# Macaron block: the wait before the second expert rows' loads, and the order in which expert rows are added

### Which function is being tuned?

```python
# H, F, E, TOP_K = 128, 512, 8, 2
def ffn(x):                                    # x: (2048, 128)
    probs = softmax(x @ gate_w.T)
    topw, sel = top_k(probs, 2); topw /= topw.sum(-1)
    combine = (one_hot(sel, E) * topw[..., None]).sum(1)
    gate, up = split(einsum('th,efh->etf', x, gate_up_w), F)
    hact = up * gelu(gate)
    return einsum('eth,te->th', einsum('etf,ehf->eth', hact, down_w), combine)

x = x + 0.5 * ffn(layernorm(x))
x = x + mamba(layernorm(x))                    # projections, conv of 4 taps, scan over 256 steps, 16 states
x = x + 0.5 * ffn(layernorm(x))
```

### What was edited?

The last tile with rows is counted as well (`tile_end` of the last expert beside its `base`), and the loads of the second rows wait for that number of tiles instead of all 39. SyncE waits for all scatters of the last layer at the end, and VectorE for those of the first layer before the scan. First rows are added piece by piece between second rows. `output_constant()` (which makes `out_c`) comes behind the first two pieces, and the twelve matmuls of `keep_clock` become ten ahead of the wait for `out_c` and four behind the router products, without a wait for the first piece.

```diff
+LEAST_TILES = T * TOPK // P
...
-                sp.wait_ge(lo_known, l + 1)
-                counts = [sp.value_load(lo_count[0:1, r:r + 1], min_val=16 * (l * PER_SLOT[r] + 1),
-                                        max_val=16 * (l + 1) * PER_SLOT[r]) for r in range(RING)]
-                for r in range(RING):
-                    sp.wait_ge(scattered[r], counts[r])
-                sp.sem_inc(lo_landed, 1)
-                sp.wait_ge(lo_landed, l + 1)
+                sp.wait_ge(rows_known, l + 1)
+
+                def rows_of(k):
+
+                    least = [len(range(r, LEAST_TILES, RING)) if k else 1 for r in range(RING)]
+                    counts = [sp.value_load(row_count[0:1, k, r:r + 1], min_val=16 * (l * PER_SLOT[r] + least[r]),
+                                            max_val=16 * (l + 1) * PER_SLOT[r]) for r in range(RING)]
+                    for r in range(RING):
+                        sp.wait_ge(scattered[r], counts[r])
+                    sp.sem_inc(rows_landed, 1)
+                    sp.wait_ge(rows_landed, TOPK * l + k + 1)
+
+                rows_of(0)
                 sp.dma_start(lo_rows, y_rows[:, 0]).then_inc(lo_loaded, 16)
-                for r in range(RING):
-                    sp.wait_ge(scattered[r], 16 * (l + 1) * PER_SLOT[r])
+                rows_of(1)
...
+            for r in range(RING):
+                sp.wait_ge(scattered[r], 16 * 2 * PER_SLOT[r])
             sp.wait_ge(stored, 16 * len(PIECES[1]))
...
                 setup()
+                keep_clock(10)
                 pe.wait_ge(setup_copied, 3)
...
-                pe.wait_ge(x_moved, 1)
-                keep_clock(12)
+                keep_clock(4)
                 turn_group(1, 0)
...
-            def count_lo_tiles(l):
-
-                chain(dve.tensor_scalar(below[:, 0:NT], consts[:, K_TILE:K_TILE + NT], base[:, E - 1:E], None, ALU.is_lt))
-                chain(dve.tensor_reduce(lo_tiles[:], below[:].rearrange("p (m r) -> p r m", r=RING), AX.X, ALU.add))
+            def count_tiles(l):
+
+                for k, end in enumerate((base, tile_end)):
+                    i = dve.tensor_scalar(below[:, k, 0:NT], consts[:, K_TILE:K_TILE + NT], end[:, E - 1:E], None, ALU.is_lt)
+                chain(i)
+                chain(dve.tensor_reduce(tiles_in[:], below[:].rearrange("p k (m r) -> p k r m", r=RING), AX.X, ALU.add))
...
-            def add_lo(l):
-
+            def add_lo(l, i):
+
+                g, a, b = PIECES[l][i]
                 dve.wait_ge(half_w_ready, l + 1)
                 dve.wait_ge(lo_loaded, 16 * (l + 1))
-                for c in range(C):
+                for c in range(g * GC + a, g * GC + b):
...
-                add_lo(0)
-                output_constant()
+                add_lo(0, 0)
+                add_lo(0, 1)
                 add_hi(0, 0)
                 add_hi(0, 1)
+                output_constant()
                 moved_statistics(1)
+                add_lo(0, 2)
+                normalise(1, 0)
                 add_hi(0, 2)
-                normalise(1, 0)
+                add_lo(0, 3)
                 moved_statistics(2)
                 add_hi(0, 3)
                 normalise(1, 1)
+                add_lo(0, 4)
                 moved_statistics(3)
                 add_hi(0, 4)
                 normalise(1, 2)
...
+                for r in range(RING):
+                    dve.wait_ge(scattered[r], 16 * PER_SLOT[r])
                 dve.wait_ge(dg_ready, 1)
...
-            add_lo(1)
+            add_lo(1, 0)
             for i in range(len(PIECES[1])):
+                if i + 1 < len(PIECES[1]):
+                    add_lo(1, i + 1)
                 add_hi(1, i)
```

More of the change, by code:

```diff
@@ L243, in macaron_block @@
         row_w = sb("row_w", [P, TOPK, C])
-        below = sb("below", [P, RING * max(PER_SLOT)])
-        lo_tiles = sb("lo_tiles", [P, RING])
-        lo_count = sb("lo_count", [P, RING], I32)
+        below = sb("below", [P, TOPK, RING * max(PER_SLOT)])
+        tiles_in = sb("tiles_in", [P, TOPK, RING])
+        row_count = sb("row_count", [P, TOPK, RING], I32)
         get_p = sb("get_p", [P, NT], I32)
@@ L340, in macaron_block @@
         y_loaded = [[sem(f"y_loaded_{l}_{i}") for i in range(len(PIECES[l]))] for l in range(2)]
-        lo_known, lo_landed, lo_loaded, lo_added = sem("lo_known"), sem("lo_landed"), sem("lo_loaded"), sem("lo_added")
+        rows_known, lo_loaded, lo_added = sem("rows_known"), sem("lo_loaded"), sem("lo_added")
+        rows_landed = sem("rows_landed")
         x_moved = sem("x_moved")
@@ L1337, in second_weights @@
                 dve.tensor_tensor(row_w[:, 1], crossed[:, 0], crossed[:, 1], ALU.add).then_inc(half_w_ready, 1)
-            def count_lo_tiles(l):
-                chain(dve.tensor_scalar(below[:, 0:NT], consts[:, K_TILE:K_TILE + NT], base[:, E - 1:E], None, ALU.is_lt))
-                chain(dve.tensor_reduce(lo_tiles[:], below[:].rearrange("p (m r) -> p r m", r=RING), AX.X, ALU.add))
+            def count_tiles(l):
[3 more added lines that the diff above has]
+                chain(dve.tensor_reduce(tiles_in[:], below[:].rearrange("p k (m r) -> p k r m", r=RING), AX.X, ALU.add))
                 for r in range(RING):
-                    i = dve.tensor_scalar(lo_count[:, r:r + 1], lo_tiles[:, r:r + 1], 16.0, 16.0 * l * PER_SLOT[r],
+                    i = dve.tensor_scalar(row_count[:, :, r], tiles_in[:, :, r], 16.0, 16.0 * l * PER_SLOT[r],
                                           ALU.mult, ALU.add)
-                i.then_inc(lo_known, 1)
+                i.then_inc(rows_known, 1)
             def setup():
@@ L1409, in ffn @@
                     up_weights(t, t)
-                count_lo_tiles(l)
+                count_tiles(l)
                 second_weights(l)
@@ L1426, in add_hi @@
                 g, a, b = PIECES[l][i]
-                dve.wait_ge(lo_added, l + 1)
+                dve.wait_ge(lo_added, l * len(PIECES[0]) + i + 1)
                 dve.wait_ge(y_loaded[l][i], 16)
```

### Where does the old version spend its time?

The page is one execution under the profiler, slowest core; times in us unless marked ns, Lnnn a source line. Parts: engine busy times, 40 slices in busy tenths (PEclk is TensorE's granted clock), DMA queues, the critical chain, the costliest instruction groups (busy, mean ns, idle before and its releaser), DMA issues.

```text
span 443.2 us, 10114 instructions
## 1 busy us (share of the span) xinstructions
PE 397.2 (90%) x2676; PEld 309.0 (70%) x2677; DVE 298.5 (67%) x796; ACT 231.0 (52%) x588; POOL 278.3 (63%) x264
## 2 busy tenths in 40 slices
PE   8789999999996899999999989992799999999970
PEld 5359999999996444443433434671599999999960
DVE  4865555555557866998879979889655555555565
ACT  3645444444443249985858958134554444444410
POOL 2147777777534153787788878765477767777340
PEclk9869999999999699998999999997799999999995
DMA  7953111111230304754544545001111111112305
GB/s 241 384 186 90 50 47 47 42 51 45 41 115 7 95 0 144 211 150 143 147 148 141 166 138 148 1 2 47 66 55 47 48 41 51 43 44 45 112 19 189
DMA packets 21599, 41.97 MB, mean 95 GB/s; under 512 B 4606, under 2 KB 6149, under 8 KB 21313
## 3 DMA queue, kind: packets, MB, share of 16 engines
q1 hardware_dynamic: 16576, 32.29, 22.4%
q0 software_dynamic: 4992, 9.32, 7.6%
HBM read 34.12 MB, written 8.39 MB: 96 GB/s over the span
## 4 chain that ended last, share of the span: by engine, by line
PE 66%; DVE 10%; issue 8%; POOL 8%; ACT 3%; DMA 3%; POOLq 1%; DVEq 0%; SPq 0%; ACTq 0%
PE ps L927 31%; PE ps L952 16%; POOL shared L570 7%; PE ps L1087 5%; PE ps L995 2%; PE ps L853 2%; PE ps L922 2%; DVE ring_space L1513 2%; DMA xg<-xn_rows,get_i 1%; PE ps L1060 1%; DVE x L1420 1%; DVE stats L1230 1%; PE ps L1067 1%; POOL xn L549 1%; PE ps L879 1%
## 5 line engine op out<-in xcount | busy, mean ns | idle before, releaser
L927 PE MATMUL ps<-xT,w_now 128*128 128x128 f32 x1248 | 152.6, 275 | 1.0 <-ACT xT L646 0.7
L927 PEld LDWEIGHTS ps<-xT,w_now 128*128 128x128 f32 x1248 | 145.8, 192 | 1.7 <-ACT xT L646 1.1
L1384 DVE TENSOR_TENSOR hidden<-ps,hidden 128x256 f32<-128x256 f32 x156 | 58.9, 419 | 86.1 <-PE ps L927 86.1
L521 POOL DMA_INDIRECT expert_rows<-ysb,put_i x78 | 80.5, 1032 | 46.8 <-DVE ysb L1392 32.0
L663 ACT ACTIVATE hidden<-ps 128x256 f32<-128x256 f32 x156 | 51.4, 381 | 110.7 <-PE ps L927 110.5
L513 POOL DMA_INDIRECT xg<-xn_rows,get_i x78 | 80.6, 1033 | 41.2 <-issue 14.9
L952 PE MATMUL ps<-w_down,hidden 128*128 x624 | 81.9, 275 | 0.0
L570 POOL TENSOR_TENSOR shared<-ring_space,w_now 128x512 f32<-128x512 f32 x48 | 61.9, 1299 | 26.3 <-DVE ring_space L1513 15.5
L952 PEld LDWEIGHTS ps<-w_down,hidden 128*128 128x128 f32 x624 | 75.7, 192 | 0.0
L1087 PE MATMUL ps<-shared,consts 128*128 128x512 f32 x128 | 67.6, 633 | 6.4 <-POOL shared L570 6.4
L656 ACT COPY w_now<-w_gate_up 128x512 f32 x78 | 48.1, 620 | 7.3 <-issue 7.3
(11 more groups left out here) (183 smaller groups left out, 426.5 us busy)
## 6 DMA issues: line engine op xcount, KB each, us to landing
w_now<-c_rows SPq DMA_DIRECT2D x48, 256.0 KB, 3.2
w_gate_up<-in_experts SPq DMA_DIRECT2D x8, 512.0 KB, 8.3
shared<-c_rows SPq DMA_DIRECT2D x16, 256.0 KB, 3.5
xn_rows<-xn SPq DMA_DIRECT2D x8, 256.0 KB, 4.3
w_down<-in_experts SPq DMA_DIRECT2D x1, 2048.0 KB, 10.6
ring_space<-expert_rows SPq DMA_DIRECT2D x2, 1024.0 KB, 5.2
xg<-xn_rows,get_i POOLq DMA_INDIRECT x78, 2.7
expert_rows<-ysb,put_i POOLq DMA_INDIRECT x78, 2.3
```

What stands on the lines that cost most here:

```text
L521: pool.indirect_dma_start(out=y_dram[l], in_=ysb[:, t % RING, :], in_offset=None, out_offset=bass.IndirectOffsetOnAxis(ap=put_i[:, t:t + 1 ...
L927: m = pe.matmul(ps[:, bank, f * P:(f + 1) * P], w_now[:, slot % W_SLOTS, first + f * P:first + (f + 1) * P], xT[:, slot % X_SLOTS, :], sta ...
L1384: dve.tensor_tensor(hact[:, slot % H_SLOTS, half], ps[:, UP_BANK[slot % 2], half], gelu[:, slot % 2, half], ALU.mult).then_inc(hact_done, 1)
```

### What were the times without the change?

| | before |
|---|---|
| median of 3 runs | 443.69 us (443.39 to 445.83) |
| span of the profiled execution | 443.2 us |
| TensorE matmul busy | 397.2 us (90%) |
| VectorE busy | 298.5 us (67%) |
| ScalarE busy | 231.0 us (52%) |
| GpSimd busy | 278.3 us (63%) |
| HBM read, written | 34.12 MB, 8.39 MB |

### What was predicted before the run?

One path of short steps was taken as the bound: after each expert layer TensorE runs out of work and VectorE's additions into x come first. 443.7 - 4.8 - 2.2 = 436.7; predicted 436.8 us, range 434.6 to 439.8.

### What happened to the run time?

Change in run time: -1.6%.

| | before | after |
|---|---|---|
| median | 444.76 us (443.39 to 446.97, 4 runs) | 437.86 us (437.01 to 438.72, 4 runs) |
| ratio to before | 1 | 0.9843 (95% interval 0.9806 to 0.988) |
| span of the profiled execution | 443.2 us | 435.2 us |
| TensorE matmul busy | 397.2 us | 393.2 us |
| VectorE busy | 298.5 us | 298.3 us |

The account below looks back on a forecast made before the run.

Parts of the forecast that it names:

- about three: Tiles expected to be empty, since the last scatters carry almost nothing after about 135 us.
- Between the layers, forecast as 4.8 us: Behind layer 0: out_c near 142, first group normalised near 145.8 instead of 150.5; about 4.8 us lasts to the delta chain.
- the sum: Forecast total: 443.7 less 4.8 between the layers and 2.2 at the end, giving 436.7 us.
- had to end some 5 us or more before 144: Condition between the layers: with empty tiles skipped, the counted wait ends this early, so second rows come early.
- The end, forecast as 2.2 us: After the last layer: VectorE's waits for second rows, 1.62 us and later some tenths, go; last store keeps its length.
- let ten of them fill the wait for out_c: Between the layers: ten clock matmuls run right behind the setup at 140.2, filling TensorE's 3.90 us wait; four follow router products.
- the 2.6 that the prediction gave twelve at full clock: Between the layers: twelve clock-keeping matmuls take 5.30 us at the fallen clock instead of roughly 2.6.
- The strongest way to slower, priced at 445.5 us: Second rows still land near 145.2: out_c 2 us later, clock falls, fourteen matmuls instead of twelve; slower given 0.02.
- 7.0: The forecast gain, made of 4.8 us between the layers and 2.2 us at the end.

### Why was the prediction right?

**The main cause.** The kernel went from 444.76 to 437.86 us because second expert rows are loaded without waiting for the empty tiles (four in layer 0, three in layer 1; the prediction put them at about three), and because VectorE, with those rows at hand, first does what TensorE waits for. The two together make the gain: the wait alone gives less than half of it, the order alone a loss. With the counted wait alone the kernel took 441.89 us; with the new orders and the old wait it took 447.71, slower than the kernel before (443.75 beside it); with the counted wait but the old order between the layers it took 441.93. In the profiles the way from VectorE's last result copy of layer 0 to the first product with W_out, behind the scans, fell from 153.00 to 147.52 us, and from the last copy of layer 1 to the end it fell from 14.21 to 11.32.

**Between the layers, forecast as 4.8 us.** The prediction expected out_c and the first normalised group earlier, and so TensorE's first convolution. From VectorE's last result copy of layer 0 to its addition of delta, ahead of the scans, it was 28.80 us before (139.38 to 168.18) and 24.13 after (139.76 to 163.89): 4.67 us. The steps came where they were placed: first normalisation done at 146.1 (forecast 145.8), convolution from 147.46 (147.8), third normalisation done near 156.6 (156.2). A further 0.8 us was gained behind the start of the delta addition and was not in the sum; its cause is not shown. The counted wait, which for this had to end some 5 us or more before 144, ended by 136.0.

**The end, forecast as 2.2 us.** The prediction took VectorE's waits for second rows as the gain; in the profile before they are 1.62 and 0.69, together 2.3. It gained 2.89 us: 2.50 from the counted wait (11.71 us left where it was made alone, against 14.21) and about 0.4 from the order. That TensorE's work had nothing to do with it was right.

**The clock matmuls.** The prediction let ten of them fill the wait for out_c. They do, and some are needed: without the ten the kernel took 440.39 us and the first convolution 5.93 us instead of 3.70. But their new place is no source of the gain. Put back behind out_c, all twelve, the kernel took 437.58 us, and there they took 2.75 us, near the 2.6 that the prediction gave twelve at full clock. Moved alone, with the old wait and the old orders, they gave 445.85 against 443.75 us. There the wait of 1.74 us behind the ten is short, but the next, 3.60 us for the normalised group, is not, and the first convolution takes 5.52 us.

**The strongest way to slower, priced at 445.5 us.** The condition, second rows that land late, was the right one, the price too low: with the old wait the kernel took 447.71 us, 4.0 above the kernel before where 1.8 had been given. The 1.8 was for out_c and the clock between the layers, where its profile lost 1.11 us (154.11 against 153.00). The end was put at no loss, and there 12 of the 16 additions of first rows now come behind the wait: 16.15 us instead of 14.21.

**What the sum left out.** The delta addition took 2.14 us instead of 0.69, because the earlier start between the layers moved it beside a 4.5 us addition of GpSimd. It cost next to nothing in total: with the long addition split it took 0.69 again and the kernel 437.58 us, since the third scan waits for TensorE's products: it starts 9.27 us behind the start of the delta addition with the collision and 9.28 without. And the profiled spans fell by 8.0 us but the medians by 6.9: repeated, the changed kernel ran from 436.92 to 441.32 us, with the first convolution in 3.70 us in one profile and 5.40 in another. That spread was not foreseen.

**What was luck.** The sum took terms from one profile of the kernel before (443.2 us of span, mean granted clock 0.952) off a median of other executions; the listed times are some 1.8 us above the spans, so that profile belongs to a time near 445.0, an estimate. The executions split by clock. Of 64 of the kernel before, 24 had a mean granted clock of 0.959 or more (median 443.2 us) and 40 had less (445.1); of ten of the changed kernel, eight had 0.958 or more (median 437.9) and two 0.955 (440.9 and 441.3). Between executions alike in clock the gain is therefore nearer 4 to 5.3 us, and the rest of the 6.9 goes with the changed kernel's having the higher clock more often. How long the old junction is at the higher clock no profile shows. So the waits and their order were foreseen rightly; that 7.0 met the medians so closely is in part luck.

### What carries over to other kernels?

Where a fixed number of tiles is larger than what the data fills, a wait for the tiles that hold data takes the empty ones off the path, but its full worth (437.9 against 441.9 us here) appears only when the consumer's order is changed with it; the same order without the early data cost 4 us (447.7 against 443.8). Put the work that another engine waits for ahead of work that is only due later, even if the total is the same, and look for idle gaps ahead of the junction: four pieces of additions put into the last tiles of one layer, and three of the other, with GpSimd's long addition split, gave 434.4 us, on the condition that the first rows are there by then for every input. When matmuls that only keep the clock are moved, look at every wait behind them, not at the one they were moved into. And before two profiles are subtracted, compare their mean granted clocks and the clocks of the other executions: here the two groups of one kernel lay about 2 to 3 us apart.

### What did the runs show of the hardware?

**A GpSimd addition can hold up a VectorE addition to its end.** A VectorE addition with two SBUF inputs, started at 163.89, ended at 166.03, that is 0.55 us behind the end of a GpSimd addition (160.95 to 165.48); alone it takes 0.69. A VectorE operation with one input in PSUM, at 161.32, in the middle of the same GpSimd addition, took 0.67 us as always. The Trainium skill, page "SBUF — State Buffer", section "Who interferes with whom" and the lines on the shared port pair in "SBUF: two separate sides", calls this an exclusive lock between a GpSimd operation that reads SBUF and a VectorE operation with two SBUF inputs, held for the whole instruction. By that rule the trace agrees: 2.14 us is near the rest of GpSimd's instruction (1.59) and then VectorE's own time (0.69), together 2.28.

**The clock is not decided by the schedule alone.** With the same program and waits of 1.2 and 0.7 us ahead of it, the first convolution took 3.70 us at a granted clock of 1.00 in one execution and 5.40 us at 0.67 in another. With a wait of TensorE of 2.64 us (old order between the layers), of 3.60 us (clock matmuls moved alone), or without the ten clock matmuls, it took 5.43, 5.52 and 5.93 in the one profile taken of each, and none of the 26 executions of these three had a mean granted clock above 0.956; the changed kernel had 0.958 or more in eight of ten. The Trainium skill, page "TensorE: Matmul & The Clock Gate", section "What's actually happening", describes a gate set by how busy TensorE has recently been. The rows agree with that in kind: what came before the fall was waiting; why the same waits led to a fall in one execution and not in another is not shown. The start varies with the clock too. The last copy of layer 0 came at 139.15 to 142.42 us in these profiles. In the two profiles of the changed kernel, at 139.76 and 142.42, the granted clock from 10 to 20 us was 0.83 and 0.66, and 16 router products near 11 us took 1.90 and 3.42 us. So a difference of 2 us between two executions of this kernel says nothing of a change.
